# Two LoRA layers folded into one weight: gathered B rows, a halved first X block and other turns in the opening

### What does this kernel compute?

```python
# x: (8, 512, 2048); ids0, ids1: (8,); RANK = 16
# layer 0: W0 (2048, 2048), A (32, 16, 2048), B (32, 2048, 16)
h = einsum('bsd,brd->bsr', x, A0[ids0])
x = x + x @ W0.T + bias0 + einsum('bsr,bor->bso', h, B0[ids0])
# layer 1: W1 (2048, 2048), A (32, 2048, 16), B (32, 16, 2048), scaling 2
h = einsum('bti,bir->btr', x, A1[ids1])
x = x + x @ W1.T + bias1 + 2 * einsum('btr,bro->bto', h, B1[ids1])
```

### Which lines change?

Five edits, all of them in the first few steps. B0's rows and B1's rows are each fetched by one indirect DMA on GpSimd's queue, with 128 row numbers that are computed on the chip (id * 16 + lane); the ids are loaded by ScalarE's queue, and once more broadcast to 16 partitions each. X's first block comes in two halves with a semaphore each: the first half behind parts 0 and 1, then four of the eight A1 loads (the other four stay on ScalarE's queue), then parts 2 and 3, then the second half. Steps 0 and 1 no longer have turns of parts 2 and 3 between their matmuls; these follow step 1 and its part products. ScalarE and VectorE split X tiles earlier than before, in another order with the weights. The idle transposes between the first turned parts and step 0 go from 72 to 20.

```diff
+            def gather_rows(layer, rows, table, landed):
+                pool.wait_ge(gather_made, 1)
+                nc.gpsimd.indirect_dma_start(rows[:, :], None, table.rearrange("s r n -> (s r) n"),
+                                             bass.IndirectOffsetOnAxis(ap=gather[:, layer:layer + 1], axis=0)
+                                             ).then_inc(landed, 16)
...
                 nc.gpsimd.tensor_tensor(w_raw[:, s % RAW, :], v_part[:, n0 % PRAW, mm, :],
                                         v_part[:, n1 % PRAW, mm, :], ALU.add).then_inc(w_summed, 1)
+                if s == 1:
+                    gather_rows(0, b0_rows, lora_b0, b0_loaded)
+                if s == 3:
+                    gather_rows(1, b1_rows, lora_b1, b1_loaded)
...
# SyncE
-            for l, ids_d in enumerate((ids0, ids1)):
-                sp.dma_start(ids[0:1, l, :], ids_d.rearrange("(o n) -> o n", o=1)).then_inc(ids_loaded, 16)
             for n in range(2):
                 load_part(n)
-            for k in range(KH):
-                load_x(0, 1, 1, k)
+            for o in range(TT):
+                load_x(0, 1, 1, 2 * o)
+            sp.wait_ge(ids_loaded, 32)
+            for b in range(BATCH // 2, BATCH):
+                load_a1(b)
             for n in range(2, PIN):
                 load_part(n)
-            sp.wait_ge(ids_loaded, 32)
-            for b in range(BATCH):
-                sp.dma_start(b0_rows[b * RANK:(b + 1) * RANK, :],
-                             lora_b0[bass.ds(adapter_of(0, b), 1), :, :].rearrange("o r n -> (o r) n")
-                             ).then_inc(b0_loaded, 16)
+            for o in range(TT):
+                load_x(0, 1, 1, 2 * o + 1)
...
-                if g < 2:
-                    for b in range(4 * g, 4 * g + 4):
-                        sp.dma_start(b1_rows[b * RANK:(b + 1) * RANK, :],
-                                     lora_b1[bass.ds(adapter_of(1, b), 1), :, :].rearrange("o r n -> (o r) n")
-                                     ).then_inc(b1_loaded, 16)
...
# ScalarE
+            for l, ids_d in enumerate((ids0, ids1)):
+                act_e.dma_start(ids[0:1, l, :], ids_d.rearrange("(o n) -> o n", o=1)).then_inc(ids_loaded, 16)
+            for l, ids_d in enumerate((ids0, ids1)):
+                act_e.dma_start(ids_rows[:, l:l + 1], ids_d.rearrange("(b o) -> b o", o=1)
+                                .broadcast_to([BATCH, RANK])).then_inc(ids_rows_loaded, 16)
...
-            for b in range(BATCH):
+            for b in range(BATCH // 2):
                 slot = act_e.value_load(ids[0:1, 1, b:b + 1], min_val=0, max_val=SLOTS - 1)
                 act_e.dma_start(a1_raw[:, b, :, :], ...
-            for s in range(2):
-                w_split_hi(s)
+            x_split_hi(0, 0)
+            w_split_hi(0)
+            for k in range(1, KS):
+                x_split_hi(0, k)
+            w_split_hi(1)
             for n in PARTS_AT[-1]:
                 split_part_hi(n)
-            for k in range(KS):
-                x_split_hi(0, k)
...
-            for n, ks in zip(PARTS_AT[0], ((4, 5), (6, 7))):
+            for k in range(KS, KH):
+                x_split_hi(0, k)
+            for n in PARTS_AT[0]:
                 for mm in range(2):
                     copy_part(n, mm)
-                for k in ks:
-                    x_split_hi(0, k)
...
# VectorE
+            dve.wait_ge(lane_made, 1)
+            nc.vector.tensor_single_scalar(lane[:, :], lane[:, :], RANK - 1, ALU.bitwise_and).then_inc(lane_made, 1)
+            dve.wait_ge(lane_made, 2)
+            dve.wait_ge(ids_rows_loaded, 32)
+            nc.vector.scalar_tensor_tensor(gather[:, :], ids_rows[:, :], float(RANK), lane[:, :], ALU.mult, ALU.add
+                                           ).then_inc(gather_made, 1)
...
+            for k in range(KS):
+                x_split_lo(0, k)
             for s in range(2):
                 w_split_lo(s)
             for n in PARTS_AT[-1]:
                 split_part_lo(n)
-            for k in range(KS):
-                x_split_lo(0, k)
...
# TensorE
-            keep_clock(72)
+            keep_clock(20)
...
                     if s == 0:
-                        turns = turns[:2]
+                        turns = []
                     elif s == 1:
-                        turns, behind = [(PARTS_AT[0][1], mm) for mm in range(2)], turns
+                        turns, behind = [], turns
...
                     if s == 1:
                         for n in products:
                             add_part_g(n)
+                        for n in PARTS_AT[0]:
+                            for mm_ in range(2):
+                                turn_part(n, mm_)
                         turn_b0_rows(0)
                         for n, mm_ in behind:
                             turn_part(n, mm_)
                         turn_b0_rows(1)
```

More of the change, by code:

```diff
@@ L315, in two_layer_lora_kernel @@
         b_more = over("b_more", [P, 2, P], fp32, "q_half")
+        ids_rows = over("ids_rows", [P, 2], i32, "q_half", 512)
+        lane = over("lane", [P, 2], i32, "q_half", 544)
+        gather = over("gather", [P, 2], i32, "q_half", 576)
         acc = [pb(f"acc{i}") for i in range(BANKS)]
@@ L367, in two_layer_lora_kernel @@
         ids_loaded = sem("ids_loaded")
+        ids_rows_loaded = sem("ids_rows_loaded")
+        lane_made = sem("lane_made")
+        gather_made = sem("gather_made")
+        x_first = [sem(f"x_first{i}") for i in range(2)]
         bias_loaded = sem("bias_loaded")
@@ L440, in stores, with wait_block @@
             return sum(MH // 2 if by_columns(p, b) else MH for p in range(pl))
+        def wait_block(eng, pl, b):
+            if (pl, b) == (0, 3):
+                for half in range(2):
+                    eng.wait_ge(x_first[half], 16 * KS)
+            else:
+                eng.wait_ge(x_loaded[b], (pl + (b != 3)) * 16 * KH)
         def wait_x(eng, q, which):
@@ L445, in wait_x @@
             pl = q // NPROD
-            eng.wait_ge(x_loaded[block_no(dh, th)], (pl + 1) * 16 * KH)
+            wait_block(eng, pl, block_no(dh, th))
             if pl < PRE and dh == pl:
@@ L618, in load_x @@
                     row = (half * KH + kh * KS) * P
+                    landed = x_first[kh] if (pl, b) == (0, 3) else x_loaded[b]
                     sp.dma_start(flat(x_pre[:, b, o, kh * KS:(kh + 1) * KS, :]),
-                                 w1_t[(2 * pl + th) * TT + o, :, row:row + SW]).then_inc(x_loaded[b], 16)
+                                 w1_t[(2 * pl + th) * TT + o, :, row:row + SW]).then_inc(landed, 16)
                 else:
@@ L723, in store, with load_a1 @@
                                          ).then_inc(out_stored[b], 16)
-            for l, ids_d in enumerate((ids0, ids1)):
-                sp.dma_start(ids[0:1, l, :], ids_d.rearrange("(o n) -> o n", o=1)).then_inc(ids_loaded, 16)
+            def load_a1(b):
+                sp.dma_start(a1_raw[:, b, :, :], lora_a1[bass.ds(adapter_of(1, b), 1), :, :]
+                             .rearrange("o p (k r) -> (o p) k r", r=RANK)).then_inc(a1_loaded, 16)
             for n in range(2):
                 load_part(n)
-            for k in range(KH):
-                load_x(0, 1, 1, k)
+            for o in range(TT):
[3 more added lines that the diff above has]
+                load_a1(b)
             for n in range(2, PIN):
                 load_part(n)
-            sp.wait_ge(ids_loaded, 32)
-            for b in range(BATCH):
-                sp.dma_start(b0_rows[b * RANK:(b + 1) * RANK, :],
-                             lora_b0[bass.ds(adapter_of(0, b), 1), :, :].rearrange("o r n -> (o r) n")
-                             ).then_inc(b0_loaded, 16)
+            for o in range(TT):
+                load_x(0, 1, 1, 2 * o + 1)
             for n in PARTS_AT[-1]:
@@ L852, in _ @@
                                     base=0, channel_multiplier=1).then_inc(ident_made, 1)
+            nc.gpsimd.iota(lane[:, :], [[0, 2]], base=0, channel_multiplier=1).then_inc(lane_made, 1)
             nc.gpsimd.memset(mask[:, :], 2.0).then_inc(mask_made, 1)
@@ L940, in x_split_hi @@
                 else:
-                    wait_x(act_e, q, 0)
+                    if q == 0:
+                        act_e.wait_ge(x_first[k // KS], 16 * KS)
+                    else:
+                        wait_x(act_e, q, 0)
                     src = x_tile(q, 0, k)
@@ L1053, in _ @@
                     a_split_hi(0)
-                    act_e.wait_ge(b1_loaded, BATCH * 16)
+                    act_e.wait_ge(b1_loaded, 16)
                     act_e.wait_ge(b0t_stored, 16)
@@ L1186, in scale_c @@
                 if k == 0:
-                    dve.wait_ge(x_loaded[block_no(half, th)], (pl + 1) * 16 * KH)
+                    wait_block(dve, pl, block_no(half, th))
                     if half == pl:
@@ L1209, in add_u_diagonal @@
                     if t == 0:
```

(8 more changed lines are left out.)

### What did one profiled run look like?

The page is one execution under the profiler, slowest core; times in us unless marked ns, Lnnn a source line. Parts: engine busy times, 40 slices in busy tenths (PEclk is TensorE's granted clock), DMA queues, the critical chain, the costliest instruction groups (busy, mean ns, idle before and its releaser), DMA issues.

```text
span 2076.8 us, 28062 instructions
## 1 busy us (share of the span) xinstructions
PE 2064.0 (99%) x9460; PEld 1716.7 (83%) x9460; DVE 1602.5 (77%) x2180; ACT 724.8 (35%) x1291; POOL 724.0 (35%) x513
## 2 busy tenths in 40 slices
PE   8999999999999999999999999999999999999999
PEld 7888888888888888888888888888888888888887
DVE  5688968877888787778878677877687886777885
ACT  5562333333333333333333333333333333333332
POOL 2135314551304452213444131545040545131453
PEclk9999999999999999999999999999999999999999
DMA  9986748985737795746796655797564789574776
GB/s 285 298 310 197 233 143 264 288 292 154 243 108 243 242 319 165 216 127 207 238 319 205 192 166 160 230 297 268 152 211 136 213 273 315 146 219 121 218 220 192
DMA packets 283900, 458.05 MB, mean 221 GB/s; under 512 B 27501, under 2 KB 88941, under 8 KB 283245
## 3 DMA queue, kind: packets, MB, share of 16 engines
q1 hardware_dynamic: 215788, 333.54, 52.2%
q10 hardware_dynamic: 67968, 122.71, 19.2%
HBM read 382.75 MB, written 74.45 MB: 220 GB/s over the span
## 4 chain that ended last, share of the span: by engine, by line
PE 92%; DVE 2%; issue 1%; DMA 0%; ACT 0%; POOL 0%; DVEq 0%; ACTq 0%; POOLq 0%
PE acc L1586 28%; PE acc L1592 28%; PE acc L1597 28%; PE h_acc L1492 2%; PE h_acc L1496 2%; PE acc L1506 1%; PE h_acc L1495 1%; DVE vp_lo L1078 0%; DVE w_lo L1083 0%; DVE x_sum L1098 0%; DMA w_second<-v_t 0%; DVE c_acc L1191 0%; DVE c_out L1240 0%; PE acc L1449 0%; PE acc L1451 0%
## 5 line engine op out<-in xcount | busy, mean ns | idle before, releaser
L893 POOL TENSOR_TENSOR w_raw<-w_raw,w_second 128x512 f32<-128x512 f32 x464 | 660.3, 1424 | 1212.2 <-DMA w_second<-wc_t 700.9
L1083 DVE TENSOR_TENSOR w_lo<-w_raw,w_hi 128x512 fp32r<-128x512 f32 x672 | 590.5, 881 | 409.6 <-ACT w_hi L930 407.0
L930 ACT ACTIVATE w_hi<-w_raw 128x512 fp32r<-128x512 f32 x672 | 424.2, 632 | 1239.8 <-PE acc L1597 1071.8
L1586 PE MATMUL acc<-xop_hi,w_hi 128*128 128x512 f32 x2688 | 724.7, 390 | 2.1 <-DVE c_out L1240 1.2
L1597 PE MATMUL acc<-xop_hi,w_lo 128*128 128x512 f32 x2688 | 722.6, 390 | 0.0
L1592 PE MATMUL acc<-xop_lo,w_hi 128*128 128x512 f32 x2688 | 722.2, 390 | 0.0
L1586 PEld LDWEIGHTS acc<-xop_hi,w_hi 128*128 128x128 f32 x2688 | 502.6, 188 | 106.9 <-ACT w_hi L930 2.9
L1597 PEld LDWEIGHTS acc<-xop_hi,w_lo 128*128 128x128 f32 x2688 | 503.7, 188 | 103.9
L1592 PEld LDWEIGHTS acc<-xop_lo,w_hi 128*128 128x128 f32 x2688 | 503.6, 188 | 103.6 <-DVE xop_lo L1109 0.2
L1109 DVE TENSOR_TENSOR xop_lo<-x_sum,xop_hi 128x512 fp32r<-128x512 f32 x240 | 158.5, 680 | 3.8 <-ACT xop_hi L943 3.0
L1098 DVE TENSOR_TENSOR x_sum<-x_in 128x512 f32<-128x512 f32 x160 | 160.6, 1004 | 0.7
(11 more groups left out here) (107 smaller groups left out, 1033.2 us busy)
## 6 DMA issues: line engine op xcount, KB each, us to landing
w_raw<-wc_t SPq DMA_DIRECT2D x448, 256.0 KB, 3.7
w_second<-wc_t ACTq DMA_DIRECT2D x320, 256.0 KB, 4.4
w_raw<-v_t SPq DMA_DIRECT2D x208, 256.0 KB, 4.2
w_second<-v_t ACTq DMA_DIRECT2D x144, 256.0 KB, 4.5
x_in<-x_t SPq DMA_DIRECT2D x128, 256.0 KB, 6.1
out_t<-c_out SPq DMA_DIRECT2D x128, 256.0 KB, 5.2
w_part<-w_t SPq DMA_DIRECT2D x32, 512.0 KB, 8.4
x_pre<-w_t SPq DMA_DIRECT2D x64, 256.0 KB, 5.8
```

Of the source, the lines that this page charges most:

```text
L893: nc.gpsimd.tensor_tensor(w_raw[:, r, :], w_raw[:, r, :], w_second[:, n % RAW2, :], ALU.add if sign > 0 else ALU.subtract).then_inc(w_summ ...
L930: nc.scalar.activation(flat(w_hi[:, s % RING, :, :]), w_raw[:, r, :], ACT.Copy).then_inc(w_hi_ready, 1)
L1083: nc.vector.tensor_tensor(flat(w_lo[:, s % RING, :, :]), w_raw[:, s % RAW, :], f(flat(w_hi[:, s % RING, :, :])), ALU.subtract).then_inc(w_ ...
L1586: nc.tensor.matmul(bank[:, :], w_hi[:, s % RING, kk, :], xop_hi[:, place, :], start=(k == 0), stop=False)
```

### How long did it take before?

| what | value |
|---|---|
| time, median of 3 runs | 2080.15 us |
| the profiled execution's span | 2076.8 us |
| TensorE busy | 2064.0 us (99%) |
| VectorE busy | 1602.5 us (77%) |
| ScalarE, GpSimd busy | 724.8 us, 724.0 us (35% each) |
| DMA, mean of the span | 221 GB/s |
| DMA, mean of 0 to 64 us | 303 GB/s |
| DMA, 10 to 15 us | 379 GB/s |
| TensorE busy, 60 to 120 us | 59.21 of 60 us |

### What did the forecast say?

TensorE, busy 99% of the span, was taken as the bound; only its late start and early holes could be won. First product 3.8 us and third step 4.8 us earlier gave 2080.15 - 5 = about 2075 us, range 2069 to 2079.5.

### Faster or slower?

The edit hardly moved the run time (+0.22%).

The changed kernel took 2084.21 us (median of 17 runs, 2082.8 to 2088.15), the kernel before, run beside it, 2079.72 us (17 runs). The ratio is 1.0022, with a 95% interval of 1.0015 to 1.0028: slower by 4.5 us, where about 5 us faster had been forecast, and outside the forecast range.

A forecast was written before the change was run, and what follows sets the result against it.

The forecast's parts named there:

- The first product near 12.3 us: Opening: with half of X's first block queued ahead, splits begin near 11.5 us and the first product starts 3.8 us earlier.
- the 3.8 us forecast from the halves: Opening: gain at the first product, from 16.07 to near 12.3 us, from queuing half of X's first block ahead.
- The third step 22.2 us after the first, at 34.5 us: First product's third step: expected near 34.5 us instead of 39.33 us, 4.8 us earlier.
- 3 us of standing there, for A1's low half: Behind step 1: first part products wait for A1's low half, seen at about 19 us; TensorE idles nearly 3 us.
- a wait of 2.44 us for a copied part: Between first and third step: a 2.44 us wait in the kernel before, counted among the holes to be won.
- 1.7 us for the lower clock: Between first and third step: a stretch at granted clock 0.81 in the kernel before, worth about 1.7 us.
- One gather takes the issues away and moves B0 faster: B0 and B1 loads: removes issues (B0's take 9.99 us), parts 4 and 5 requested some 5 us sooner, B0 probably faster.
- Nearly all of it reaches the end: After the third step: TensorE's later waits are few and move along, so about 5 us reaches the end time.
- The way to the other side: Opening: 20 idle transposes let the clock fall, first steps slow, moved turns lose the rest; near 2083 us; slower 0.06.

### Why was the prediction wrong?

**What made the kernel slower.** The main cause is a late third step of the first product: 43.81 us in place of 39.33, 4.5 us, where the kernel lost 4.5 us in the median. Two parts of the change made it, and neither alone gives the measured loss. First, VectorE computes the row numbers of the gathers ahead of its first copy of a turned part, and waits 10.78 us for the ids broadcast over the partitions, until 12.46 us; TensorE stands 6.57 us meanwhile, and the first product starts at 18.07 us in place of 16.07. Second, the turns of parts 2 and 3 no longer run between the matmuls of steps 0 and 1 but behind them; part 2 is turned at 28.74 us in place of 19.64, and with it come later the copies of parts 2 and 3, the sums made of them, and the weight splits. (The turns were put back together with ScalarE's order of copies and X splits, so the two are one cause here.) With the turns alone put back, the third step started at 39.64 us and the ratio to the kernel before was 0.9998 (0.9989 to 1.0007); with the row numbers alone moved right behind the first copies, 39.88 us and 1.0011 (1.0002 to 1.002), and moved further back, behind the first splits, 40.94 us and 1.0001 (0.9992 to 1.001); with the turns back and the row numbers right behind the copies, 37.15 us and 1.0001 (0.9992 to 1.001). Measured by the third step, the wait for the ids cost 3.9 us beside the moved turns and 2.5 us without them; the moved turns cost 4.2 and 2.7 us. Which of the two is the heavier the ratios do not show: with the row numbers at the one late place half of the loss stays, at the other none, and the kernel that has the earlier third step of these two has the longer time.

**"The first product near 12.3 us".** It was argued that half of X's block lands near 11.5 us and releases the splits. This half was nearly right: the split began at 12.15 us. The step that failed is that nothing else would be later. The wait for the broadcast ids stands in the diff, in VectorE's queue ahead of the copies, and the sum had no term for it; it lasted 10.78 us and put the first product at 18.07 us. Without that wait ahead of the copies the first product started at 13.22 to 14.17 us, so of the 3.8 us forecast from the halves 1.9 to 2.9 us were to be had.

**"The third step 22.2 us after the first, at 34.5 us".** The forecast saw the chain turn, copy, sum and split go behind step 1, and priced it with 3 us of standing there, for A1's low half; from the 23.3 us of the kernel before it took out a wait of 2.44 us for a copied part and 1.7 us for the lower clock. (Those 1.7 us come out as 0.95 us for the granted 0.81 over 30 to 35 us and 0.75 us for the 0.85 over 35 to 40 us.) Measured were 25.7 us, and 26.7 us with the ids out of the way; with the turns back in their place 23.5 us. The stand for A1's low half was 1.25 us, less than the 3 us. The mis-sized term is the wait for a copied part, which the moved turns lengthened instead of removing: part 5's turn waits for ScalarE's copy of part 4, which in its queue comes behind the weight splits and the splits of parts 2 and 3, so the delay of these parts came back as one wait of 4.21 us (2.44 us before) and a clock of 0.74 over 35 to 40 us.

**"One gather takes the issues away and moves B0 faster".** This held, but it was no gain of its own. Parts 4 and 5 were asked for at 13.45 us in place of 18.86, and at full share the DMA engines moved 388 GB/s from 20 to 25 us, where the kernel before had moved 161. The time so won was then given away: from 25 to 30 us the engines were busy to 0.45, since the next parts could not be asked for before parts 2 and 3 were turned. And with both causes removed, ScalarE waited for X's second half, which landed only at 23.35 us, behind four A1 matrices and parts 2 and 3.

**"Nearly all of it reaches the end".** For the delay this held by the median, 4.5 us at the third step and 4.5 us in the time; in the traced execution less simply. For the gain it did not hold. The same instructions can be followed through one execution of each kernel (us later than in the kernel before, minus is earlier):

| | third step | a wait for a weight split, 67.53 us before | a wait for an eviction, 158.12 us | another, 218.75 us | end |
|---|---|---|---|---|---|
| the change | 4.48 | 3.81 | 3.85 | 4.14 | 5.7 |
| row numbers behind the first splits | 1.61 | 0.95 | 0.95 | 2.84 | 4.2 |
| row numbers behind the first copies | 0.55 | -0.11 | -0.11 | 1.47 | 2.8 |
| turns back | 0.31 | -0.34 | -0.33 | 0.94 | 0.7 |
| turns back, row numbers behind the first copies | -2.18 | -2.83 | -2.78 | -1.82 | -1.3 |

From 67 to 158 us nothing changes. Behind that waits for evictions come in that the kernel before did not have, 0.9 us between 194 and 198 us in the last four of these rows, and they differ from kernel to kernel. So with both causes removed a lead of 2.8 us at 158 us was 1.3 us at the end, and in the medians nothing was left of it (ratio 1.0001). Whether these waits follow from the change or differ between the executions of one kernel, which spread over 6 us, stays open: there is one trace of each. So the third step foretells the end of a trace only roughly: what was added behind it was 0.4 to 2.6 us in these five.

**The way to the other side** that was named, a cold clock through steps 0 and 1 and an end near 2083 us, came close to the time, but not by that mechanism. The clock did fall to its lower level (0.50 from 10 to 15 us), while TensorE waited for the ids, but the first two steps did not run slow: they took 6.5 us, from 18.07 us. In the kernel with both causes removed, 50 transposes in place of 20 kept the clock at the upper level from 10 to 15 us, and the time was 2079.4 us against 2078.26 us: no gain. That the end came near the named 2083 us is luck.

### What carries over to other kernels?

When a diff adds a wait to an engine's queue, ask what stands behind it in that queue, and not only who uses its result: an index computation of 0.16 us, put one place too early, held a copy for over 6 us, and with the same lines behind the copies nobody waited for its result. Work that is moved off the path of TensorE (turns between matmuls) may be what feeds the path two steps later; follow it through the other engines' queues before calling it moved. And when two suspected causes are each undone alone, undo both too, but look in its trace for a wait that the edits themselves brought in. A mark in the opening also tells the end only so far: a kernel that was level with the one before at 158 us still ended 2.8 us later in its trace.

### What was not expected of the hardware?

Two tiny loads took 9 us beside large ones: the two broadcasts of 8 ids to 128 partitions (128 values of 4 bytes, 0.5 KB each) were issued by 3.1 us and the wait for them ended at 12.46 us, in four other executions between 11.21 and 13.40. By 12.46 us the DMA engines had moved some 2.9 MB (5 us at 195 GB/s, 5 us at 232, 2.5 us at 316). Small size alone does not make a load slow: the same ids as one row of 8 each, issued from the same queue ahead of the broadcasts, by 1.66 us, were read by ScalarE at 4.2 us. From 4 to 9 us ScalarE's queue moved 192 packets that come to 0.00 MB, beside 916 packets and 1.28 MB of SyncE's: the broadcasts went out in many tiny packets between those of the large loads. That this is why they were slow was not tested.

While B0's rows were loaded to 16 partitions at a time, the full DMA engines moved 161 GB/s from 20 to 25 us, and with one gather over 128 partitions 388 GB/s in the same stretch (353 to 389 in all seven kernels with the gather). Other loads ran beside both, and no run changed the gather alone, so how much of this is the 16 partitions is not shown. The Trainium skill (SBUF — State Buffer, section "Door 1: The DMA port swizzle") says that the bandwidth goes by how many of SBUF's 16 ports the partitions reach, and that partitions 0 to 15 reach 4 of them, measured there at 104 GB/s for a transfer of 1 MiB. The trace agrees in direction, with other loads mixed into its 161 GB/s.

GpSimd's gather of 1 MB took 1.13 to 1.65 us to issue, but 2.92 us in both executions where VectorE was subtracting A1's halves (2.3 us) at the time. From issue to landing it took 8.3 to 10.5 us in the seven executions, so here a gather had to go out that much ahead.

A stand of TensorE of the same length did not always lower its clock: behind 2.44 us that ended at 32.70 us the kernel before was granted 0.81 over 30 to 35 us and 0.85 over 35 to 40 us; behind 2.44 us that ended at 31.33 us, with the turns back and the row numbers behind the copies, it kept 1.00 through both. It is one execution of each.
